# Moving candidate lists behind the pivot in a top-64 attention stage

**Trace summary.** How to read it: one execution, slowest core, us unless ns; L and a number is a source line. 1 busy time by engine, 2 the same in 40 slices (tenths; PEclk the granted TensorE clock), 3 DMA queues, 4 the chain that set the end, 5 groups by cost and what they waited for, 6 DMA issues and landing times. The chain is left out here.

```text
span 2715.9 us, 34880 instructions
## 1 busy us (share of the span) xinstructions
PE 2206.3 (81%) x10182; PEld 1299.0 (48%) x10182; DVE 2204.6 (81%) x9006; ACT 1574.5 (58%) x2342; POOL 570.0 (21%) x427
## 2 busy tenths in 40 slices
PE   6599646677777758888888989899895799988997
PEld 3566434334444424444454445555553455545665
DVE  1512599999999989899999888998998999998445
ACT  1121234455666636767777777777774788875222
POOL 0000002222223213222222233223231131422000
PEclk9599666789889979999999999999998899989999
DMA  2000000000000000000000000000000000002000
GB/s 66 1 0 0 16 1 1 1 1 1 1 1 1 1 0 1 1 1 1 1 1 1 1 1 1 1 1 1 1 1 1 1 1 1 1 3 69 1 1 16
DMA packets 18068, 13.64 MB, mean 5 GB/s; under 512 B 6972, under 2 KB 15814, under 8 KB 17862
## 3 DMA queue, kind: packets, MB, share of 16 engines
q1 hardware_dynamic: 13824, 8.92, 1.2%
q10 hardware_dynamic: 4038, 2.37, 0.3%
HBM read 9.19 MB, written 2.10 MB: 4 GB/s over the span
## 5 line engine op out<-in xcount | busy, mean ns | idle before, releaser
L903 PE MATMUL bank<-hT,qT 128*128 128x512 f32 (+3 forms) x1280 | 581.7, 591 | 205.8 <-ACT R L580 120.6
L1238 DVE MAX8 cand<-R 128x8 f32<-128x12 f32 (+15 forms) x4096 | 685.8, 220 | 5.7 <-ACT R L580 3.7
L935 PE MATMUL bank<-WP,Y 128*128 128x512 f32 x1088 | 588.7, 635 | 0.5 <-ACT WP L637 0.2
L447 POOL TENSOR_TENSOR X<-R,X 128x144 f32<-128x144 f32 (+15 forms) x64 | 168.2, 2628 | 1875.7 <-ACT X L623 1875.7
L919 PE MATMUL bank<-ident,R 128*128 128x128 f32 x2176 | 440.8, 286 | 49.3 <-ACT WP L637 34.7
L903 PEld LDWEIGHTS bank<-hT,qT 128*128 128x128 f32 x1280 | 240.7, 207 | 468.2 <-issue 192.3
L630 ACT ACTIVATE R<-R,negm 128x144 f32<-128x144 f32 (+15 forms) x256 | 309.7, 1212 | 181.6 <-DVE F L1309 181.6
L920 PE MATMUL bank<-nidentb,F 128*128 128x128 bf16 x2176 | 407.4, 223 | 0.0
L919 PEld LDWEIGHTS bank<-ident,R 128*128 128x128 f32 x2176 | 313.8, 144 | 194.6 <-issue 80.9
L637 ACT ACTIVATE WP<-bank 128x512 f32<-128x512 f32 x544 | 317.9, 593 | 95.8 <-PE bank L920 84.6
L580 ACT ACTIVATE R<-bank 128x1024 f32<-128x1024 f32 (+7 forms) x384 | 290.9, 772 | 127.9 <-PE bank L903 70.2
(11 more groups left out here) (243 smaller groups left out, 2714.7 us busy)
## 6 DMA issues: line engine op xcount, KB each, us to landing
R<-in_L_attn_Wkv ACTq DMA_DIRECT2D x2, 512.0 KB, 7.9
out<-X SPq DMA_DIRECT2D x1, 1024.0 KB, 5.1
R<-in_L_ffn_gate_w SPq DMA_DIRECT2D x1, 1024.0 KB, 7.0
R<-in_L_ffn_up_w SPq DMA_DIRECT2D x1, 1024.0 KB, 9.6
out<-X SPq DMA_DIRECT2D x4, 256.0 KB, 2.3
R<-in_L_attn_Wq ACTq DMA_DIRECT2D x1, 512.0 KB, 6.2
WP<-in_L_attn_Wo ACTq DMA_DIRECT2D x1, 512.0 KB, 11.0
R<-in_L_ffn_wi SPq DMA_DIRECT2D x1, 256.0 KB
```

Of the source, the lines that this page charges most:

```text
L447: pool.tensor_tensor(OV[i - 2][:, 0:n], S[:, k % NS, i, 0:n], OV[i - 2][:, 0:n], ALU.subtract)\
L903: last = pe.matmul(to, qT[:, k % 2, i, :], hT[:, a:b], start=True, stop=b < n, skip_group_check=True)
L935: pe.matmul(bank[6], Y[:, j, :], PT[:, (blocks_before(k) + j) % 4, :], start=(j == 0), stop=(j == k // 4))\
L1238: mark(dve.max(cand[:, :, c, i], lists(S[:, k % NS, i, 0:n], n, c)))
```

**Starting point.**

| what | before |
|---|---|
| time, median of 3 runs | 2712.11 us (2709.88 to 2712.58) |
| the profiled execution: its time, its span | 2717.66 us, 2715.9 us |
| TensorE busy | 2206.3 us (81%) |
| VectorE busy | 2204.6 us (81%) |
| ScalarE busy | 1574.5 us (58%) |
| GpSimd busy | 570.0 us (21%) |

**Reference program.**

```python
dots = jnp.einsum('bhid,bhjd->bhij', q, k) * SCALE
dots = jnp.einsum('bhij,hk->bkij', dots, pre_proj)
dots = jnp.where(causal, NEG_INF, dots)
topk_vals = jax.lax.top_k(dots, K)[0]           # K = 64
thresh = topk_vals[..., -1:]
dots = jnp.where(dots < thresh, NEG_INF, dots)
attn = jax.nn.softmax(dots, axis=-1)
out = jnp.einsum('bhij,bhjd->bhid', attn, v)
```

**Modification.** The lists of the next group get other places. Each of the 16 merge stages now has one list beside it (unit 0) where it had two (units 0 and 1). Unit 2's 16 lists, which stood beside the doubt steps, now stand in one block behind unit 0's `below`, after the cut. Unit 1's lists stand beside the doubt steps. Unit 3's stay beside the steps that pick the threshold. The order of `below` is 0, 3, 2, 1 where it was 0, 1, 3, 2: VectorE's own second unit comes after GpSimd's two. The number of instructions of every kind stays.

```diff
                 def beside(step, ins):
                     mark(ins)
                     stage = done[0]
-                    list_step(k + 1, 2 * step, 2)
+                    list_step(k + 1, step, 1)
                     dve.wait_ge(s_dve, stage)
                     return step + 1
...
             def below(k, i):
-                u, n = GU * k + (0, 1, 3, 2)[i], wide(k // 4)
+                u, n = GU * k + (0, 3, 2, 1)[i], wide(k // 4)
...
                 judged = done[0]
-                list_step(k + 1, 2 * CH, 4)
+                list_step(k + 1, CH, 4)
                 dve.wait_ge(s_dve, judged)
                 mark(dve.tensor_reduce(doubts[:, 0, 0:1], doubt[:, :], AX.X, ALU.max))
                 judged = done[0]
-                list_step(k + 1, 2 * CH + 4, 4)
+                list_step(k + 1, CH + 4, 4)
                 dve.wait_ge(s_dve, judged)
                 mark(dve.transpose(doubts[:, 1, :], doubts[:, 0, :]))
                 judged = done[0]
-                list_step(k + 1, 2 * CH + 8, 4)
+                list_step(k + 1, CH + 8, 4)
                 dve.wait_ge(s_dve, judged)
                 mark(dve.tensor_reduce(flag[:, 0:1], doubts[0:1, 1, :], AX.X, ALU.max))
                 judged = done[0]
-                list_step(k + 1, 2 * CH + 12, 4)
+                list_step(k + 1, CH + 12, 4)
                 dve.wait_ge(s_dve, judged)
...
                 below(p, 0)
                 if p >= 2:
                     weigh_heads(p - 2)
-                for i in (1, 3, 2):
+                list_step(p + 1, 2 * CH, CH)
+                for i in (3, 2, 1):
                     below(p, i)
                 threshold(p)
```

**Effect.** New time over old: 0.9875, so faster.

| what | before | after |
|---|---|---|
| time, median | 2712.35 us (4 runs) | 2677.14 us (2675.6 to 2682.66, 4 runs) |
| ratio to before, 95% interval | | 0.9875 (0.9858 to 0.9893) |
| the profiled execution's span | 2715.9 us | 2680.7 us |
| VectorE busy | 2204.6 us | 2162.9 us |
| TensorE busy | 2206.3 us | 2205.8 us |

The kernel became 35 us faster, 1.25%, where 85 us were forecast. The first fence has groups of instructions of the kernel after, in the columns of the earlier trace rows: line, count, busy us, mean ns, idle before.

A forecast was written before the change was run, and what follows sets the result against it. VectorE was taken to set the pace, closely coupled with ScalarE. At most 101 us of waits plus some 58 us of unit order gave a ceiling near 159 us; 85 us were counted, giving 2627 us, range 2580 to 2690 us.

The forecast's parts named there:

- ScalarE's counting starts up to 2.6 us earlier: At the cut: 16 lists, 3.5 us of VectorE's work a group, move behind it, so cut and ScalarE's counting come earlier.
- the moved lists fill VectorE's wait for the counts: Behind the cut: the moved lists occupy VectorE while it would wait for ScalarE's counts, saving at most 101 us.
- VectorE's second unit saves 1.49 us at 1808 columns: Behind GpSimd's two units: about 2.10 us instead of 3.59 us; scaled, 0.9 us a group, some 58 us over 64 groups.
- a short wait for GpSimd's second unit: In VectorE's new unit order: VectorE may meet a short wait for GpSimd's second unit; no size given.
- 5 us from the first 16 groups, 60 from the 30 in the middle, 20 from the last 18: Split of the expected gain over narrow, middle and widest groups, 85 us in all.
- the next limit in the widest tiles: In the widest groups TensorE, at 95% busy, becomes the next limit; in the middle, at 85%, it leaves room.
- A bubble in each merge stage: If one list no longer covered merge latency: 0.15 us in 1024 stages, 154 us, ending at about 2780 us; held unlikely.

**Why the forecast had the direction right and the size wrong.**

The kernel became faster, 2677 us, within the range of 2580 to 2690 us, but by 35 us and not by the 85 us forecast. The main cause of the outcome: in the middle and wide tiles an earlier cut does not bring the counts as much earlier, because ScalarE's counting instructions stand in a fixed order among its drains of the transposes of the group before, and TensorE hands those over one key block each 1.59 us. VectorE's waits behind the cut, for the counts and for GpSimd, were 100.8 us before and 109.9 us after. The number that shows the cause: with the second matmul of each transposed block left out (one block each 1.30 us) VectorE's wait for the counts fell from 50.1 to 3.8 us and the changed kernel from 2677 to 2624 us, while 41.9 us of needless copies put into ScalarE's order cost the changed kernel about 10 us by the medians (1.1 us between the first and the last cut of the profiled execution). With the shorter transposes in both kernels the change is worth 53 us: 18 of the 50 us that are missing come back. What the rest went to is not shown by a run of its own.

Point by point:

- Forecast: ScalarE's counting starts up to 2.6 us earlier, and the moved lists fill VectorE's wait for the counts, at most 101 us. This is the step that failed. Half of it came: the wait for the counts fell by 50.7 us, and a new wait of 59.8 us for GpSimd came in its stead. ScalarE's idle time before the cut (166.8 us, 79.5 us after) was read as slack in front of the counts. A part of it only hid the wait for the next link of ScalarE's order: in a group of tile 9 ScalarE's waits for transposes between the cut and the last count rose from 1.08 to 2.41 us as its wait of 1.53 us for the cut went. The 2.6 us were also a mean over all groups; in the first six tiles, where ScalarE idled most for the cut, VectorE hardly waited for counts at all, 0 to 0.8 us a group in the mean of a tile.
- Forecast: VectorE's second unit saves 1.49 us at 1808 columns, some 58 us in all. The mechanism was right, 3.59 us became 2.10 us in the trace; the total was 41.7 us. The scaling gave too much: in the trace before, the second units take 137.5 us in all and the first 87.6 us, so at most 49.9 us could go. In the narrowest tiles the second unit did not run beside GpSimd's subtractions for long before (0.62, 0.47 and 0.65 us at 144, 272 and 400 columns, against 0.37, 0.50 and 0.64 us for the first), so there was next to nothing to save. At 272 and 400 columns it even became longer, 0.71 and 0.83 us; there it now runs beside the operations that GpSimd does next.
- Forecast: VectorE may also meet a short wait for GpSimd's second unit. It was named and not priced, and measured 59.8 us, over both of GpSimd's units. The trace before had the pieces: in tile 9 GpSimd's first subtraction began 1.7 us behind the cut and took 3.1 us, so two end 7.9 us behind it; VectorE's own work ahead of the second result, now with 16 lists in it, is done 7.4 us behind the cut in the trace after. In tiles 6 to 14 it is mostly no loss of its own, since VectorE waits for the counts right behind it: 44.7 us of the 59.8 us lie in groups with such a wait. In tile 15 it is not so: there VectorE waits 14.2 us for GpSimd in four groups and not at all for counts. With the lists moved and the order of the units put back, these waits were gone and the kernel took 2695 us, 18 us more, with 71 us more in VectorE's own units.
- Forecast: 5 us from the first 16 groups, 60 from the 30 in the middle, 20 from the last 18. Between the cuts the change saved 1.0 us in the first 16 groups, 26.4 us in the 30 in the middle and 5.6 us in the last 18, less than half in each. TensorE was named as the next limit in the widest tiles by its busy share, 95%. In tiles 6 to 14 its total work is not the limit: the same work on TensorE takes 43.9 us less in tiles 6 to 15 when 16 lists are moved out of the threshold (2645 us in all). It limits by the moment at which its transposes are done. In tile 15 the forecast may have been right: moving the 16 lists gained nothing there (133.7 us from its first to its last cut, 133.9 us without), and the shorter transposes did (128.5 us). The change cost 3.8 us in that tile, which the forecast did not allow for.
- A bubble in each merge stage, if one list no longer covers its latency, was held for unlikely. It did appear, only in the narrow tiles and small: with one list a stage took 0.53 us in tile 1, with two 0.56 us, though a list there takes 0.08 us of VectorE's time when 16 stand in a row; in the last group, which has no lists, a stage took 0.53 us as well. So 16 fewer lists shortened the way from the first merge to the cut by 0.3 to 0.8 us in the first three tiles, and by 2.7 us in tile 12.

The loop that sets the period of the middle and wide tiles after the change is this: counts, threshold, masks, exponentials, transposes, drains, counts. The trace bears it out. Followed back from the masks of the third group of tile 9, over two groups and each instruction to what released it, the kernel after passes through no merge and no cut; the kernel before passes through two cuts. Ahead of the transposes the way after also leads through TensorE's scores and outputs, which stand before them in its order. The pivot is not in the loop, so what is taken from in front of the cut turns into waits; the threshold is, with 32 lists beside its steps, and 16 of them moved out of it gave another 32 us. In tiles 0 to 5 VectorE is the limit nearly throughout (its longer waits there are 0.5 to 0.8 us a group before the masks, and one of 1.0 us for GpSimd), and moving its work about gives next to nothing.

What stays open: what tile 15 lost, and whether the counts set ahead of the drains in ScalarE's order would give the rest. That might hold up TensorE, which has two banks for its transposes, and was not tried. The shorter transposes also take work from TensorE altogether, so their 53 us are no price of the order alone.

**What to carry to other kernels.**

Before an event is moved earlier for the sake of an engine that idles for it, follow that engine's own order of instructions to what it waits for next: the idle time is worth only the part by which that next input is already there, and it is to be read by stage, not as a mean over stages. Find the loop that closes from one iteration to the next and look for the filler that stands in it; work that fills latency on the loop is not free, and belongs into the waits of the same engine off the loop. When two engines get in each other's way, putting one behind the other only pays beyond the wait that takes the place of the collision.

**What the runs showed of the hardware.**

Here a VectorE operation with two tensor inputs (L1296, which reads its row twice) does not share with GpSimd, it stands still: issued 0.04 us behind a GpSimd subtraction of 4.03 us, the operation that takes 2.10 us alone took 5.89 us. It works the other way about too: in the kernel before, GpSimd's second subtraction came up while such an operation was at work and took 5.84 us. MAX8, with one input, took 2.03 to 2.05 us at 1808 columns beside GpSimd and alone. The Trainium skill, page "SBUF — State Buffer", section "Who interferes with whom", says that an operation with two SBUF inputs contends with a GpSimd instruction that reads SBUF, and that one with at most one SBUF input does not, outside the modes that use both port pairs. The trace agrees, with 5.89 us for the first and 2.05 us for MAX8.

In the narrow merge stages of this kernel one short list as filling costs nothing, and a second one does. Of the kernel after, two merge stages of tile 1 with one short list each; the columns are start and length in us:

```profile
456.01 0.29 DVE L1267 TENSOR_TENSOR W<-W 128x256 f16<-128x256 f16 x1
...
456.42 0.18 DVE L1238 MAX8 cand<-R 128x8 f32<-128x20 f32 x1
456.54 0.29 DVE L1267 TENSOR_TENSOR W<-W 128x256 f16<-128x256 f16 x1
```

Of the kernel before, the same stages with two lists each:

```profile
458.57 0.27 DVE L1267 TENSOR_TENSOR W<-W 128x256 f16<-128x256 f16 x1
...
458.96 0.26 DVE L1238 MAX8 cand<-R 128x8 f32<-128x20 f32 x2
459.13 0.27 DVE L1267 TENSOR_TENSOR W<-W 128x256 f16<-128x256 f16 x1
```

And of the kernel after, the starts of two stages of the last group, which has no lists beside them:

```profile
2392.93 0.29 DVE L1267 TENSOR_TENSOR W<-W 128x256 f16<-128x256 f16 x1
...
2393.46 0.29 DVE L1267 TENSOR_TENSOR W<-W 128x256 f16<-128x256 f16 x1
```

From merge to merge it is 0.53 us without a list, 0.53 us with one and 0.56 us with two. The first short list costs nothing there, because the stage waits for its own result in any case; the second costs 0.03 us.
